# Feed-forward stages: query/key rotation ahead of scaling, projections ahead of sums, first maxima and exponentials one row earlier

**Profile.** How to read it: one execution, slowest core, us unless ns; L and a number is a source line. 1 busy time by engine, 2 the same in 40 slices (tenths; PEclk the granted TensorE clock), 3 DMA queues, 4 the chain that set the end, 5 groups by cost and what they waited for, 6 DMA issues and landing times.

```text
span 2579.3 us, 43351 instructions
## 1 busy us (share of the span) xinstructions
PE 1981.1 (77%) x14817; PEld 1243.5 (48%) x14880; DVE 1545.7 (60%) x2479; ACT 1247.0 (48%) x2826; POOL 1028.1 (40%) x838
## 2 busy tenths in 40 slices
PE   2788888876988897578888784597587878885596
PEld 1455555533555554245555542385244644542485
DVE  6566666646799877556666645486444344335486
ACT  2455555537799876345655544242522222224242
POOL 2444544424677757244445432333123032002333
PEclk9799999977799879689999986798899999996698
DMA  6000000011000001000000002202200000000202
GB/s 208 1 1 2 1 2 2 1 49 45 19 24 23 21 17 42 5 1 1 2 2 1 1 1 106 68 23 62 85 0 0 0 1 0 0 0 11 66 23 65
DMA packets 43928, 63.32 MB, mean 25 GB/s; under 512 B 7504, under 2 KB 33488, under 8 KB 42736
## 3 DMA queue, kind: packets, MB, share of 16 engines
q1 hardware_dynamic: 39232, 51.96, 6.6%
q0 software_dynamic: 4544, 9.35, 1.1%
HBM read 45.26 MB, written 21.18 MB: 26 GB/s over the span
## 4 chain that ended last, share of the span: by engine, by line
PE 25%; issue 16%; POOL 7%; DVE 5%; ACT 4%; DMA 2%; POOLq 0%; SPq 0%; DVEq 0%; ACTq 0%
POOL sorted_x L2001 3%; PE PS L1706 3%; PE PS L447 2%; PE PS L1688 2%; PE PS L411 1%; POOL arena L2394 1%; DVE arena L754 1%; PE PS L1689 1%; PE PS L1690 1%; POOL arena L925 1%; PE PS L481 1%; PE PS L1696 1%; PE PS L470 1%; PE PS L457 1%; PE PS L499 1%
## 5 line engine op out<-in xcount | busy, mean ns | idle before, releaser
L1480 POOL TENSOR_TENSOR arena<-arena 128x1024 f32<-128x1024 f32 x128 | 299.8, 2364 | 138.6 <-ACT arena L1414 138.6
L634 ACT ACTIVATE arena<-PS,arena 128x128 f32<-128x128 f32 x512 | 180.4, 371 | 103.8 <-DVE arena L781 103.1
L936 POOL TENSOR_TENSOR arena<-arena 128x512 f32<-128x512 f32 x128 | 132.2, 1040 | 212.3 <-DVE arena L788 209.5
L1388 PE MATMUL PS<-con,arena 128*128 128x128 f32 x1024 | 159.9, 302 | 48.1 <-DVE arena L1464 45.7
L767 DVE SCALAR_TENSOR_TENSOR arena<-arena 128x512 f32<-128x512 f32 x128 | 96.4, 794 | 161.3 <-ACT arena L620 161.3
L411 PE MATMUL PS<-arena,con 128*128 128x512 f32 x128 | 92.6, 813 | 122.3 <-POOL arena L925 122.1
L754 DVE SCALAR_TENSOR_TENSOR arena<-PS,fcol,big 128x512 f32<-128x512 f32 x256 | 175.8, 743 | 17.5 <-PE PS L320 13.7
L318 PE MATMUL PS<-arena_r 128*128 128x512 f32 x216 | 137.4, 636 | 63.1 <-DVE arena_r L1901 43.2
L1388 PEld LDWEIGHTS PS<-con,arena 128*128 128x128 f32 x1024 | 121.2, 152 | 122.7 <-issue 94.1
L1414 ACT ACTIVATE arena<-PS,arena 128x512 f32<-128x512 f32 x256 | 154.9, 688 | 50.4 <-DVE arena L1445 48.6
L1464 DVE COPY arena<-PS 128x512 f32<-128x512 f32 x256 | 165.9, 685 | 22.4 <-PE PS L1388 21.9
(11 more groups left out here) (366 smaller groups left out, 4865.1 us busy)
## 6 DMA issues: line engine op xcount, KB each, us to landing
big<-in_gu SPq DMA_DIRECT2D x16, 512.0 KB, 8.2
sorted_x<-in_slots SPq DMA_DIRECT2D x2, 2515.5 KB, 15.2
arena<-sorted_x SPq DMA_DIRECT2D x6, 774.0 KB, 7.9
big<-in_dn SPq DMA_DIRECT2D x16, 256.0 KB, 8.6
arena<-expert_y SPq DMA_DIRECT2D x16, 256.0 KB, 3.4
big<-in_wqkv SPq DMA_DIRECT2D x2, 1536.0 KB, 8.8
arena<-q_split SPq DMA_DIRECT2D x96, 32.0 KB
arena<-k_split SPq DMA_DIRECT2D x96, 32.0 KB
```

The source lines that it names most:

```text
L634: act.activation(pr[:, u % 2, t, :], PS[:, u % 2, t * P:(t + 1) * P], ACT.Exp, bias=nmax[:, u % 2, t:t + 1], accum_out=psum_[:, u % 2, t:t ...
L936: g.tensor_tensor(pn[:, u % 2, :, :], pr[:, u % 2, :, :], pinv[:, u % 2, :].unsqueeze(2).broadcast_to([P, TPB, P]), ALU.mult).then_inc(s(" ...
L1388: tr = pe.transpose(PS[:, 4 + t % 2, kt * P:(kt + 1) * P], pp[:, st % 2, t, kt * P:(kt + 1) * P], ident)
L1480: g.tensor_tensor(a, a, mk[:, hp, 2 * half:2 * half + 2, :], ALU.mult).then_inc(s("a_masked"), 1)
```

**Old kernel.**

| what | value |
|---|---|
| median of 3 runs | 2569.08 us (2563.82 to 2571.6) |
| the profiled execution's own time | 2581.15 us |
| its span | 2579.3 us |
| granted TensorE clock, mean | 0.871 |
| busy, share of the span | PE 77%, PEld 48%, DVE 60%, ACT 48%, POOL 40% |
| start of `attended` (line 481) in six successive rows of ffn1 | 1210.06, 1268.79, 1325.72, 1383.49, 1441.98, 1500.38 us |

**Reference program.**

```python
h = shift_token(x)
q, k, v = jnp.split(h @ wqkv, 3, axis=-1)      # 512 columns each
q = l2norm(q) * qs
k = l2norm(k) * ksc
q, k = rotary_xpos(q, k)                       # two products per half, then a difference and a sum
o = local_attention(q, k, v)                   # windows of 64, each sees itself and the one before
x = x + o @ wo
h = layernorm(shift_token(x)) * lg + lb
a, g = jnp.split(h @ w1 + b1, 2, axis=-1)
x = x + (a * gelu(g)) @ w2 + b2
```

**Patch.** On VectorE, unit j + 1 is rotated before unit j is scaled, and the scaling of the last unit moves to the start of the next row. The first two maxima of a row move to the end of the row in front, as does the first group of exponentials on ScalarE. TensorE projects units 2 and 3 before it sums units 1 and 2, and `attended` stands before the last sum. On GpSimd the addition of squares is a function of its own, and the first normalisation of a row stands before the shifted copies of the values. The layer norm's variance stands behind the scores. The values' projections use the banks 5, 6, 4, 7 instead of 5, 6, 7, 5.

```diff
         PAIRS = 4
+        V_BANK = (5, 6, 4, 7)
         ROWS = B * DEPTH
...
                     if i == 2:
+                        pe.wait_ge(s("oT_ready"), START + at(N, NCH))
+                    if i == 3:
                         pe.wait_ge(s("qk_log"), START + at(N, PAIRS, PAIRS))
-                    if i == 3:
-                        pe.wait_ge(s("v_act"), START + at(N, TPB // 2, 1))
                     off = WINDOW + i * P
-                    product(pe, PS[:, 5 + i % 3, :], (h_hi[:, off:off + P], h_lo[:, off:off + P]), wqkv_hi[:, layer, 2 * INNER:],
+                    product(pe, PS[:, V_BANK[i], :], (h_hi[:, off:off + P], h_lo[:, off:off + P]), wqkv_hi[:, layer, 2 * INNER:],
                             wqkv_lo[:, layer, 2 * INNER:]).then_inc(s("v_proj"), 1)
...
                 project_values(r, 3)
+                turned(r, 0)
+                scores(r, 1)
                 if p is not None:
                     hidden_variance(p)
-                turned(r, 0)
-                scores(r, 1)
                 turned(r, 1)
...
                 turned(r, 6)
+                proj(2)
                 total(1)
-                proj(2)
                 turned(r, 7)
+                proj(3)
                 total(2)
                 values(r, 3)
-                proj(3)
                 if nx is not None:
                     scores(nx, 0)
+                attended(r)
                 total(3)
-                attended(r)
...
                 act.wait_ge(s("v_proj"), START + at(N, TPB, i + 1))
-                act.activation(vs[:, 0, i, :], PS[:, 5 + i % 3, :], ACT.Copy).then_inc(s("v_act"), 1)
+                act.activation(vs[:, 0, i, :], PS[:, V_BANK[i], :], ACT.Copy).then_inc(s("v_act"), 1)
...
                     hidden_input(p)
+                    rnorm(r, 3)
                 take_values(r, 0)
-                exponentials(r, 0)
+                exponentials(r, 1)
                 take_values(r, 2)
...
                     ln_square(e_hidden(f, p))
-                exponentials(r, 1)
-                if p is not None:
                     ln_rstd(e_hidden(f, p), 3)
...
                 norm(0)
+                square(1)
                 exponentials(r, 7)
-                square(1)
                 take_heads(r, 2)
...
                 square(3)
-                norm(3)
+                if nx is not None:
+                    exponentials(nx, 0)
...
                     rnorm(0, j - 1)
+            exponentials(0, 0)
             for r in range(ROWS):
...
                 v.wait_ge(s("v_proj"), START + at(N, TPB, i + 1))
-                v.tensor_copy(vs[:, 0, i, :], PS[:, 5 + i % 3, :]).then_inc(s("v_dve"), 1)
+                v.tensor_copy(vs[:, 0, i, :], PS[:, V_BANK[i], :]).then_inc(s("v_dve"), 1)
...
                 b_in = nx if nx is not None and nx < B else None
-                maxima(r, 0)
+                inverse(r, 0)
                 take_values(r, 1)
-                maxima(r, 1)
                 if p is not None:
                     hidden_centre(p)
+                    scaled(r, 3)
                 take_values(r, 3)
-                inverse(r, 0)
                 inverse(r, 1)
+                take_turned(r, 0)
                 if p is not None:
                     hidden_scale(p)
-                take_turned(r, 0)
                 maxima(r, 2)
...
                 inverse(r, 6)
-                scale(0)
                 rotated(1)
...
                 take_turned(r, 6)
-                scale(1)
+                scale(0)
                 rotated(2)
                 take_turned(r, 7)
+                scale(1)
+                rotated(3)
+                if nx is not None:
+                    maxima(nx, 0)
+                    maxima(nx, 1)
                 scale(2)
-                rotated(3)
-                scale(3)
                 attended(r)
...
             low(1)
+            maxima(0, 0)
+            maxima(0, 1)
             for r in range(ROWS):
...
         def ffn_pool(g, f):
-            def rotated(r, j):
+            def summed(r, j):
                 if r == ROWS:
...
                 g.tensor_tensor(t_sum[:, j % 2, :], t_sq[:, j % 2, 0, :], t_sq[:, j % 2, 1, :], ALU.add).then_inc(s("sq_summed"), 1)
+
+            def rotated(r, j):
+                if r == ROWS:
+                    return
+                N = of_row(f, r)[0]
+                J = at(N, PAIRS, j)
                 g.wait_ge(s("qk_scaled"), START + 2 * reuse(N, PAIRS, j, 2))
...
                     g.wait_ge(s("pv_done"), START + at(N, UNITS))
-                    g.wait_ge(s("p_normed"), START + at(N, UNITS))
-                    g.wait_ge(s("qk_rotated"), START + at(N, 2 * PAIRS, 2 * PAIRS))
+                    g.wait_ge(s("p_normed"), START + at(N, UNITS, 1))
                 else:
...
             for j in range(PAIRS):
+                summed(0, j)
                 rotated(0, j)
             for r in range(ROWS):
+                V = at(of_row(f, r)[0], 2 * TPB - 1)
+                normalised(r, 0)
                 shifted(r, 0)
                 shifted(r, 1)
-                g.wait_ge(s("v_shifted"), START + at(of_row(f, r)[0], 2 * TPB - 1, 4))
-                normalised(r, 0)
+                g.wait_ge(s("v_shifted"), START + V + 4)
                 normalised(r, 1)
...
                 shifted(r, 3)
-                g.wait_ge(s("v_shifted"), START + at(of_row(f, r)[0], 2 * TPB - 1, 2 * TPB - 1))
+                g.wait_ge(s("v_shifted"), START + V + 2 * TPB - 1)
                 for u in range(2, 6):
                     normalised(r, u)
+                summed(r + 1, 0)
                 rotated(r + 1, 0)
                 normalised(r, 6)
+                summed(r + 1, 1)
+                normalised(r, 7)
                 rotated(r + 1, 1)
-                normalised(r, 7)
-                rotated(r + 1, 2)
-                rotated(r + 1, 3)
+                for j in (2, 3):
+                    summed(r + 1, j)
+                    rotated(r + 1, j)
...
             g.wait_ge(s("x_ready"), START + x_of(f"ffn{f}"))
```

**Forecast.** A chain through all four engines was taken to set a feed-forward row's end. About 7 us saved, less 1 to 2 us, leaves 5.5 us a row; 14 rows give 77 us, 2569 to 2492 us, range 2445 to 2545.

**Outcome.** The kernel now needs 2.4% less time.

The kernel with the change takes 2513.18 us (median of 4 runs, 2508.19 to 2516.16) beside 2570.34 us for the kernel before (median of 4). The ratio is 0.9755, with a 95% interval of 0.9716 to 0.9794: it is faster by 57 us, and the forecast was 77. The quotient of the two medians is 0.9778, inside that interval.

The account below looks back on a forecast made before the run.

Parts of the forecast that it names:

- The main cause: Feed-forward rows, second part: VectorE scales before rotating the next unit, idling 161.3 us over 64 units until ScalarE's norm.
- The sum was 77 us: Both feed-forward stages: 14 rows with a successor times 5.5 us is 77 us, so 2569 becomes 2492 us.
- the gain of 5.5 us a row in each of 14 rows: Feed-forward rows with a successor: about 7 us saved in the second part, less 1 to 2 us at the next start.
- A unit's turn of 5.5 to 6 us, 7 us saved over three turns: Second part of a row: next unit's products fill the norm wait, so a turn falls from 8.0 to 5.5 to 6 us.
- 8.0 us for a turn of before: Second part of a row before the change: 24.0 us from first unit's second products to the last's, 8.0 us a unit.
- VectorE's own 4.4 us for products and scaling: Within a unit's turn: products and scaling take some 4.4 us of VectorE.
- A loss of 1 to 2 us at the row's start: Next row's start: variance behind the scores and one more ScalarE norm make gates some 1 to 2 us later.
- The way it could have ended slower: Row's start: hidden layer's scaling ahead of maxima delays units 2 and 3, 2 us net a row: 2597 us; slower 0.10.

**Why the prediction was right, and where its sum was off.**

**The main cause was named rightly.** The forecast was that VectorE, which scaled a unit before it rotated the next, made each unit wait for ScalarE's norm, and that rotating first fills this wait. The wait ahead of the scaling fell from 161.3 to 4.5 us, and the kernel from 2570.34 to 2513.18 us. With the whole change except that VectorE scales first again, the wait was 151.9 us and the time 2576.51, a ratio of 1.0041 to the kernel before: without that order the other moves are worth nothing.

**It is not the sole cause.** The forecast booked the gain to VectorE's order almost alone. That order by itself took the kernel to 2549.62 us, a ratio of 0.9929, or 19 of 57 us. With it and TensorE's projections ahead of its sums the ratio was 0.9856, and with everything 0.9755. In VectorE's order alone the next projection still stood behind GpSimd's addition of squares and TensorE's sum of the unit before, so the wait went to TensorE. By the quotients of the medians, each to the kernel before of its own runs (0.9926, 0.9868 and 0.9778), the three steps, VectorE's order, TensorE's projections and the moves at a row's edge (the last unit's norm, scaling and sum later, the first maxima, exponentials and normalisation earlier, the variance behind the scores), are worth about 19, 15 and 23 us. In the profiled executions the two stages together lasted 1015 us before, 980 with VectorE's order, 975 with TensorE's projections too, and 953 with everything: 35, 5 and 22 us. Both measures give the moves at the edge over a third of the gain. How the rest splits between VectorE's order and TensorE's projections stays open, since the profiled executions of those two runs lie at opposite ends of their kernels' times.

The table splits a steady row, one that has both a hidden layer of the row in front and a successor, in one profiled execution of each kernel. The head runs from VectorE's addition of the output projection to the gates of the hidden layer in front, the tail from unit 0's second products (those of the unit's second half) to the next addition. Between gates and tail lie 13.8 to 14.0 us in all of them.

| mean over 12 steady rows, us | head | gates | tail | row |
|---|---|---|---|---|
| kernel before | 10.19 | 2.74 | 31.56 | 58.27 |
| VectorE's order alone | 10.21 | 2.74 | 29.42 | 56.15 |
| VectorE's order and TensorE's projections | 10.20 | 2.74 | 29.16 | 55.89 |
| the whole change | 11.28 | 3.27 | 26.24 | 54.78 |
| the whole change without VectorE's order | 11.31 | 2.95 | 30.93 | 59.21 |
| the whole change, unit 0's norm in PSUM | 11.30 | 3.97 | 25.21 | 54.48 |
| the whole change, ScalarE's squares ahead of norms | 11.31 | 3.41 | 26.17 | 54.88 |
| the whole change with both of these | 11.31 | 3.41 | 24.25 | 52.96 |

**The sum was 77 us; the two stages gave 62 in the profiled executions, and the medians 57.** The step that failed is the gain of 5.5 us a row in each of 14 rows. By the starts of VectorE's addition of the output projection, the 12 steady rows gave 42 us, 3.5 each, and the first row of each stage, with the start of the stage before it, 10.6 and 10.1. That the first rows differ was not in the forecast, so it is luck that their 21 us, where the forecast had 11, fill part of the gap. In ffn1's first row the tail gains 5.3 us as elsewhere, and the head gains 4.8 where other rows lose. Before, the row's second maxima stood there behind a copy of the values, which had waited 2.22 us for TensorE's projection; now both maxima are done together. No run isolates this.

**A unit's turn of 5.5 to 6 us, 7 us saved over three turns:** this is the term that was mis-sized, since the tail gives 5.3 us a row. The forecast took 8.0 us for a turn of before from starts of 1413.44, 1428.97 and 1437.42 us, but only the first of these is the start of the products of a unit's second half. The other two stand in the trace of before as:

```profile
1429.62 1.40 DVE L754 SCALAR_TENSOR_TENSOR arena<-PS,fcol,big 128x512 f32<-128x512 f32 x2
1438.88 1.41 DVE L754 SCALAR_TENSOR_TENSOR arena<-PS,fcol,big 128x512 f32<-128x512 f32 x2
```

In that row of ffn1 the turns were 8.04, 8.14 and 9.26 us and became 6.05, 6.61 and 8.89: 3.9 us saved. From unit 0's second products to the next output projection the row still gained 5.8 us, since that projection no longer waits for the last unit, which the forecast did not count.

What the turn holds was mis-sized in VectorE's own 4.4 us for products and scaling. In a steady row of before, a pair of scalings took 1.29 us beside an idle GpSimd. Once it runs ahead of the wait it runs beside GpSimd, at 2.83 us, since each scaling stands until GpSimd's operation is over, and with the products' 2.71 that is 5.5 us. The trace of before had shown this already: at the start of each stage, where the scaling met GpSimd's combination of products, a pair took 3.02 to 3.42 us.

```profile
51.13 3.02 DVE L767 SCALAR_TENSOR_TENSOR arena<-arena 128x512 f32<-128x512 f32 x2 [0.68 <-ACT arena L620]
```

```profile
51.88 1.73 POOL L928 TENSOR_TENSOR arena<-arena 128x512 f32<-128x512 f32 x1
```

With the norm of the first unit read from PSUM the same pair took 1.28 us in the same place, so the second operand in SBUF is what makes it slow.

That cure alone did not show in the time (2512.17 us), and neither did ScalarE's squares put ahead of its norms (2511.89); the two together took 2493.22 us. By the table, the norm in PSUM takes 1.0 us off the tail, but in that execution more gates ran at the lower clock, and they took 0.7 us back. The squares' order takes 0.1 us off by itself and 1.0 on top of the norm in PSUM. So two limits lie close together in the tail, and a third cost, TensorE's clock at the gates, hid the first cure.

**A loss of 1 to 2 us at the row's start:** right in size. In the row of ffn1 looked at, the gates started 15.20 us after the output projection instead of 13.53, and over the steady rows everything ahead of the tail grew by 1.8 us. TensorE now waits 2.3 us for the hidden layer's scaling ahead of the gates, where it did not wait before. What the forecast left out is that clock goes with the wait in some rows: 3 of 14 rows' gates took 4.54 us instead of 2.84, and none in the kernel before. The longer head is there without VectorE's order too (11.31 us) and not with VectorE's order and TensorE's projections alone (10.20), so it comes from the moves at the row's edge. That among these the variance's place behind the scores is the cause is read from the chain, which goes from the scores through the variance and its reciprocal root to the gates; no run put it back by itself.

**The way it could have ended slower**, attention units 2 and 3 delayed at the row's start by more than the second part saves, did not happen. Their maxima started 11.15 us after the addition of the output projection instead of 9.42, less than the tail gained. The hidden layer's scaling was no new cause of this, as it stood ahead of these maxima before too.

**What to carry to other kernels.**

When an engine waits for a long chain ahead of a short operation, put the next item's independent work there, but follow the other engines' queues to the end: here VectorE's order was worth 19 us alone and 57 with the orders on TensorE and at the row's edge that go with it, while those without it were worth nothing. An operation's duration from a trace holds for its neighbours at that time; moved beside a busy GpSimd, the scaling took 2.2 times as long. Where curing one suspected limit changes nothing in the time, look at the stretch that it should shorten and at what took the gain back, and cure the second limit as well: two cures of 1 us each by the medians made 20 us together, though one of them had taken 1.0 us a row off the tail by itself.

**What the runs showed of the hardware.**

A VectorE operation with both tensors in SBUF took 1.29 us a pair beside an idle GpSimd and 2.83 us beside its two-input operations, and those grew from 1.27 to 1.71 us. With one tensor in PSUM it took 1.28 us beside a busy GpSimd. This is in line with the Trainium skill, page SBUF — State Buffer, section Who interferes with whom, by which a VectorE instruction with two SBUF inputs contends with a GpSimd instruction that reads SBUF, and one with at most one SBUF input (outside the two-port modes) does not. The same section of the Trainium skill calls what the two engines share an exclusive lock. The traces agree: the two scalings of the pair ended 0.55 us after the end of the GpSimd operation beside each, and so did, within 0.02 us, all 97 scalings of the kernel with the change that took over 0.8 us. VectorE stood until GpSimd's operation was over, and GpSimd's next one lost 0.44 us in its turn.

TensorE's granted clock fell behind a short pause in some rows and not in others. In a row of the kernel with the first unit's norm in PSUM it was 1.00 over the head of the row; then came a wait of 2.51 us, and over the hidden layer's gates behind it the clock was 0.62, a mean over its two levels of 2.4 and 1.2 GHz. The six matmul records took 4.54 us instead of 2.84. In a row of the kernel with the change a pause of 2.29 us left the clock at 1.00 and the gates at 2.84 us. In the kernel before, where TensorE does not wait there, all 14 groups took 2.74 us.
